# Flamingo block with routed experts: expert tiles of two halves, biases kept on the chip, and the last step's work moved among the last tiles

**Trace summary.** How to read it: one execution, slowest core, us unless ns; L and a number is a source line. 1 busy time by engine, 2 the same in 40 slices (tenths; PEclk the granted TensorE clock), 3 DMA queues, 4 the chain that set the end, 5 groups by cost and what they waited for, 6 DMA issues and landing times.

```text
span 717.0 us, 19435 instructions
## 1 busy us (share of the span) xinstructions
PE 617.0 (86%) x6856; PEld 498.2 (69%) x6856; DVE 486.2 (68%) x1361; ACT 460.3 (64%) x834; POOL 380.2 (53%) x431
## 2 busy tenths in 40 slices
PE   3589998998999999989999999899998786579750
PEld 1466676775878787878788888687877665567540
DVE  1555777868877676767776878878776642357871
ACT  5267788787877778767787777677846241265410
POOL 2001446355262727262577686757777561477473
PEclk9588999999999999999999999999999977899995
DMA  3737506324644545425446465275555466586222
GB/s 96 248 112 280 187 24 211 131 82 169 190 129 121 159 123 156 123 83 156 148 134 185 134 189 141 74 208 155 146 162 149 127 168 222 163 215 182 92 63 73
DMA packets 92063, 105.92 MB, mean 148 GB/s; under 512 B 10816, under 2 KB 60736, under 8 KB 91712
## 3 DMA queue, kind: packets, MB, share of 16 engines
q1 hardware_dynamic: 72208, 68.75, 32.0%
q10 hardware_dynamic: 12080, 20.19, 8.0%
q0 software_dynamic: 7680, 15.74, 7.7%
HBM read 62.18 MB, written 42.47 MB: 146 GB/s over the span
## 4 chain that ended last, share of the span: by engine, by line
PE 68%; issue 8%; DVE 8%; ACT 6%; POOL 5%; DMA 3%; ACTq 1%; SPq 0%; POOLq 0%; DVEq 0%
PE ps L1296 8%; PE ps L1282 7%; PE ps L1374 7%; PE ps L1321 4%; PE ps L1540 4%; PE ps L1547 4%; PE ps L1437 4%; PE ps L1419 4%; PE ps L1427 4%; PE ps L1549 4%; POOL yg L591 3%; PE ps L1353 3%; PE ps L1366 2%; PE ps L1449 2%; PE ps L1343 2%
## 5 line engine op out<-in xcount | busy, mean ns | idle before, releaser
L572 POOL DMA_INDIRECT xbin<-xs,idx x120 | 117.8, 981 | 44.0 <-issue 32.0
L1112 DVE TENSOR_REDUCE smax<-ps 128x8 f32<-128x512 f32 x128 | 87.3, 682 | 42.1 <-PE ps L1374 42.0
L591 POOL DMA_INDIRECT yg<-ybin,idy x88 | 86.8, 986 | 23.4 <-issue 21.2
L599 POOL TENSOR_TENSOR yr<-x 128x256 f32<-128x256 f32 x69 | 50.9, 740 | 89.0 <-DVE x L1148 84.1
L679 ACT ACTIVATE prT<-ps 128x512 f32<-128x512 f32 x128 | 76.0, 594 | 33.0 <-PE ps L1282 32.9
L1117 DVE TENSOR_TENSOR pr<-ps,smax 128x512 f32<-128x512 f32 x128 | 88.5, 691 | 4.4
L1282 PE MATMUL ps<-cst,pr 128*128 128x128 f32 x512 | 80.4, 280 | 2.6 <-ACT prT L679 2.6
L530 POOL TENSOR_TENSOR ve<-mv,eps_s 128x4 f32<-128x4 f32 x32 | 6.4, 198 | 142.3 <-DVE mv L975 142.2
L783 ACT ACTIVATE hb<-ps,wt 128x256 f32<-128x256 f32 x88 | 41.6, 472 | 55.6 <-PE ps L1540 47.8
L1282 PEld LDWEIGHTS ps<-cst,pr 128*128 128x128 f32 x512 | 58.9, 142 | 24.6 <-issue 17.7
L1374 PEld LDWEIGHTS ps<-kexp,qexp 64*128 64x128 f32 x1024 | 72.0, 199 | 1.9
(11 more groups left out here) (162 smaller groups left out, 1299.0 us busy)
## 6 DMA issues: line engine op xcount, KB each, us to landing
wt<-in_wcat SPq DMA_DIRECT2D x75, 320.5 KB, 3.1
xbin<-zero ACTq DMA_DIRECT2D x8, 2304.0 KB, 12.4
xr<-xbin SPq DMA_DIRECT2D x88, 128.0 KB, 2.9
ybin<-yr SPq DMA_DIRECT2D x88, 128.0 KB, 3.0
xin<-in_x SPq DMA_DIRECT2D x16, 256.0 KB, 3.5
cT<-in_ctxT SPq DMA_DIRECT2D x16, 256.0 KB
part<-in_x SPq DMA_DIRECT2D x16, 256.0 KB, 3.8
out<-part SPq DMA_DIRECT2D x16, 256.0 KB, 2.6
```

What stands on the lines that cost most here:

```text
L572: pool.indirect_dma_start(out=xbin[GROUP_OF[r] % 2], out_offset=bass.IndirectOffsetOnAxis(ap=idx[:, r, j // 2, i:i + 1], axis=0), in_=xs[: ...
L591: pool.indirect_dma_start(out=gathered(c)[:, j // 2, i, :], out_offset=None, in_=ybin[GROUP_OF[c]], in_offset=bass.IndirectOffsetOnAxis(ap ...
L1112: dve.reduce_max(smax[:, r, :], s4, AX.X).then_inc(v_max, 1)
```

**Old kernel.**

| what | value |
|---|---|
| median of three runs | 721.06 us (718.2 to 721.08) |
| the profiled execution's own time, and its span | 718.86 us, 717.0 us |
| busy TensorE, VectorE, ScalarE, GpSimd | 617.0, 486.2, 460.3, 380.2 us |
| chain that ended last, by engine | TensorE 68%, VectorE 8%, issue 8%, ScalarE 6%, GpSimd 5%, DMA 3% |
| weights of a tile, 75 loads by SyncE | 320.5 KB each, 3.1 us to landing |
| rows of a tile, 88 loads by SyncE | 128 KB each, 2.9 us to landing |
| gathers by GpSimd into one buffer | 88 of 0.99 us |

**Computes.**

```python
scores = softmax(xt @ gate_w.T); top_vals, idx = top_k(scores, 2)
xs = xt[:, None, :] * weights[:, :, None]
for e in range(8):
    mask = (idx == e)
    h = silu(xs @ w1[e].T + b1[e])
    x2 = h @ w2[e].T + b2[e]
    x3 = xs @ w3[e].T + b3[e]
    y = y + sum(x2 * x3 * mask[:, :, None], axis=1)
z = (silu(xt @ sw1.T) * (xt @ sw2.T)) @ sw3.T
out = x + tanh(g_ffn) * (y + z)
```

**Change tried.** A tile still has 256 rows, but each half of 128 rows has an expert of its own, so that a group's bins are rounded up to 128 rows for each expert; the groups need 20, 20, 20 and 16 tiles, 76 in place of 88. Each half has its own entry in the table, its own load of rows and of weights, its own up matmul, its own Silu with its own bias, and its own addition of biases. The biases b3 and b2 of all experts are loaded once, in step 2, and VectorE takes those of a half by a register that it reads from the table; the weight rows shrink from 641 to 385 floats. A weight buffer is free again once the down matmuls are done, not once the biases are added. The steps number 18 in place of 19: what the last chunk did in step 18 (shared expert, top two, its sum) now stands between the first of the remaining tiles, and the gathered chunks and the units are spread anew over them. The residual buffers are 13 in place of 14.

```diff
-NT = [2 * CHUNK * (b - a) // T + E - 1 for a, b in GROUPS]
+NT = [(2 * CHUNK * (b - a) // P + E) // TP for a, b in GROUPS]
-WROW = 5 * P + 1
+WROW = 3 * P + 1
-PARTS = 14
+PARTS = 13
-STEPS = NC + 3
+STEPS = NC + 2
-UNIT_AFTER = [min(DOWN + 2 + 4 * u, TILES - 1) for u in range(UNITS)]
+LATE_BEHIND, LATE_EVERY = 6, 4
+UNIT_AFTER = [min(DOWN + 10 + 4 * u, TILES - 1) for u in range(UNITS)]
...
+        tile_of_late = []
+        for c in late:
+            g = GROUP_OF[c]
+            ready = FIRST_TILE[g] + NT[g] - 1 + LATE_BEHIND
+            tile_of_late.append(max([ready, SUMMED + 1] + [t + LATE_EVERY for t in tile_of_late[-1:]]))
+        by_unit = [c for c, t in zip(late, tile_of_late) if t > TILES - 2]
...
             def rows_load(t):
-                row = sp.value_load(table[0:1, g, 0, j:j + 1], min_val=0, max_val=(E + 1) * CAP - T)
-                if t >= RING:
-                    sp.wait_ge(p_tx, t - RING + 1)
-                sp.dma_start(xr[:, t % RING, :, :],
-                             xbin[g % 2][bass.ds(row, T), :].rearrange("(a p) d -> p a d", p=P)).then_inc(s_xr[t % RING], 16)
+                for i in range(TP):
+                    h = TP * j + i
+                    row = sp.value_load(table[0:1, g, 0, h:h + 1], min_val=0, max_val=(E + 1) * CAP - P)
+                    if t >= RING and not i:
+                        sp.wait_ge(p_tx, t - RING + 1)
+                    sp.dma_start(xr[:, t % RING, i, :], xbin[g % 2][bass.ds(row, P), :]).then_inc(s_xr[t % RING], 16)
             def weights_load(t):
-                row = sp.value_load(table[0:1, g, 1, j:j + 1], min_val=0, max_val=(E - 1) * P)
-                if t >= WRING:
-                    sp.wait_ge(v_x32, t - WRING + 1)
-                sp.dma_start(wt[:, t % WRING, :], wcat[bass.ds(row, P), :]).then_inc(s_wt[t % WRING], 16)
+                for i in range(TP):
+                    h = TP * j + i
+                    row = sp.value_load(table[0:1, g, 1, h:h + 1], min_val=0, max_val=(E - 1) * P)
+                    if t >= WRING and not i:
+                        sp.wait_ge(p_x2, t - WRING + 1)
+                    sp.dma_start(wt[:, t % WRING, i, :], wcat[bass.ds(row, P), :]).then_inc(s_wt[t % WRING], 16)
...
+                if s == 2:
+                    sp.dma_start(b_all[:, :, :], b_rows.rearrange("(k e) -> k e", k=2).partition_broadcast(P)).then_inc(s_bias, 16)
...
-                act.activation(hb[:, t % 2, :], ps[:, bank_x(t), T:2 * T], ACT.Silu, bias=b1(t)).then_inc(a_h, 1)
+                for i in range(TP):
+                    last = act.activation(hb[:, t % 2, P * i:P * i + P], ps[:, bank_x(t), T + P * i:T + P * i + P], ACT.Silu,
+                                          bias=b1(t, i))
+                last.then_inc(a_h, 1)
...
             def tile_x3_x2(t):
-                dve.tensor_tensor(x32[:, t % 2, :, :, :], ps[:, bank_x2(t), :].rearrange("p (k a d) -> p k a d", k=2, a=TP), b32(t),
-                                  ALU.add).then_inc(v_x32, 1)
+                for i in range(TP):
+                    h = TP * j + i
+                    row = dve.value_load(table[0:1, g, 1, h:h + 1], min_val=0, max_val=(E - 1) * P)
+                    if not i:
+                        dve.wait_ge(p_x2, t + 1)
...
+                    last = dve.tensor_tensor(x32[:, t % 2, :, i, :], sums[:, :, i, :], b_all[:, :, bass.ds(row, P)], ALU.add)
+                last.then_inc(v_x32, 1)
...
             for t in range(SUMMED, TILES):
+                tile_x3_x2(t)
                 tile_out(t)
+                if t == SUMMED:
+                    top_two(NC - 1)
+                if t == DOWN:
+                    shared(NC - 1, 0)
+                if t == DOWN + 2:
+                    shared(NC - 1, 1)
+                    weights_of_all(NC - 1)
+                if t == DOWN + 3:
+                    z_add(NC - 1)
...
-                pe.matmul(ps[:, TA, T:2 * T], w1(t), xc[:, t % 4, :], start=True, stop=True).then_inc(p_g, 1)
+                for i in range(TP):
+                    last = pe.matmul(ps[:, TA, T + P * i:T + P * i + P], w1(t, i), xc[:, t % 4, P * i:P * i + P],
+                                     start=True, stop=True)
+                last.then_inc(p_g, 1)
...
                 tile_second(t)
+                if t == DOWN:
+                    shared_second(NC - 1, 0)
+                if t == DOWN + 1:
+                    shared_first(NC - 1, 1)
+                if t == DOWN + 2:
+                    shared_second(NC - 1, 1)
+                if t == DOWN + 3:
+                    z(NC - 1)
```

More of the change, by code:

```diff
@@ L87 @@
 C_STEPS = C_BASE + E
-C_LOWER = C_STEPS + CAP // T
+C_LOWER = C_STEPS + CAP // P
 C_TILE = C_LOWER + E * E
-C_END = C_TILE + NTMAX
+C_END = C_TILE + TP * NTMAX
 SC0 = 0
@@ L223, in build @@
         cnt, ntile, before = sb("cnt", [P, E]), sb("ntile", [P, E]), sb("before", [P, E])
[L224 to L227, removed]
+        over, under = sb("over", [P, E, CAP // P]), sb("under", [P, E, E])
+        past = sb("past", [P, TP * NTMAX, E])
+        texp, tfirst, trow, twt = (sb(n, [P, TP * NTMAX]) for n in ("texp", "tfirst", "trow", "twt"))
+        table = sb("table", [P, len(GROUPS), 2, TP * NTMAX], I32)
         chosen, w_in, w_out = (sb(n, [P, CT, E]) for n in ("chosen", "w_in", "w_out"))
@@ L231, in build @@
         xs = sb("xs", [P, 2, CT, D])
-        wt = sb("wt", [P, WRING, WROW])
+        wt = sb("wt", [P, WRING, TP, WROW])
+        b_all = sb("b_all", [P, 2, E * D])
         xr = sb("xr", [P, RING, TP, D])
@@ L290, in build @@
         late = [c for k in sorted(COMBINE_AT) if k >= STEPS - 2 for c in COMBINE_AT[k]]
-        early = [c for c in late if GROUP_OF[c] + 1 < len(GROUPS)]
-        last_group = [c for c in late if GROUP_OF[c] + 1 == len(GROUPS)]
+        tile_of_late = []
[4 more added lines that the diff above has]
+        by_unit = [c for c, t in zip(late, tile_of_late) if t > TILES - 2]
         def late_chunks(t):
-            return [c for i, c in enumerate(early) if min(SUMMED + 1 + 4 * i, TILES - 2) == t]
+            return [c for c, at_tile in zip(late, tile_of_late) if at_tile == t and t <= TILES - 2]
         def late_by_unit(u):
-            return [c for i, c in enumerate(last_group) if min(UNITS - 3 + 2 * i, UNITS - 1) == u]
-        b_all = qexp[:, 0, :, :, :].rearrange("p b g s -> p (b g s)").rearrange("p (k e) -> p k e", k=2)
+            return [c for i, c in enumerate(by_unit) if min(max(UNITS - 3 + 2 * (i - len(by_unit) + 3), 1), UNITS - 1) == u]
         w_all = qexp[:, 1, :, :, :].rearrange("p b g s -> p (b g s)").rearrange("p (k e) -> p k e", k=2)
@@ L306, in build @@
         s_table = sem("tables_of_all_experts_loaded")
-        TABLES_LOADED = 3 * 16
+        s_first = sem("up_weights_of_all_experts_loaded")
+        s_bias = sem("biases_of_all_experts_loaded")
+        TABLES_LOADED = 16
         LAST_ROW = P + 1
@@ L330, in build, with w1, w3, w2 @@
         ZERO_PARTS = 4
[L332 to L350, removed]
+        def w1(t, i):
+            return wt[:, t % WRING, i, 0:P]
+        def w3(t, i):
+            return wt[:, t % WRING, i, P + 1:2 * P + 1]
+        def w2(t, i):
+            return wt[:, t % WRING, i, 2 * P + 1:3 * P + 1]
+        def b1(t, i):
+            return wt[:, t % WRING, i, P:P + 1]
         def tile_group(t):
@@ L437, in tile_store, with load_table @@
                              yr[:, t % 3, :, :]).then_inc(stored(t)[0], 16)
+            def load_table(dst, src):
+                sp.wait_ge(p_s, at(NC, CB, 0))
+                sp.dma_start(dst, src).then_inc(s_table, 16)
             def step(s):
@@ L467, in step @@
                     load_residual(s - 1)
+                if s == STEPS - 1:
+                    load_table(w_all, w_rows.rearrange("p (k e) -> p k e", k=2))
                 if q + 2 in TILE_AT:
@@ L496, in _ @@
                 step(s)
[L497 to L500, removed]
             step(STEPS - 1)
@@ L507, in _ @@
                 tile_store(t)
+                if t == STORED + 1:
+                    sp.dma_start(w_first, w_up.rearrange("p (e n) -> p e n", e=E)).then_inc(s_first, 16)
                 for c in late_chunks(t):
@@ L510, in _ @@
             for u in range(UNITS):
+                if u == UNITS - 1:
+                    sp.wait_ge(v_dall, E)
+                    sp.dma_start(out[NC - 1].rearrange("p (t d) -> p t d", t=CT),
+                                 part[:, (NC - 1) % PARTS, :, :]).then_inc(s_st[NC - 1], 16)
                 for c in late_by_unit(u):
[L512 to L515, removed]
                     store(c)
@@ L789, in weights_load @@
                     act.wait_ge(v_tab, g + 1)
-                row = act.value_load(table[0:1, g, 1, j:j + 1], min_val=0, max_val=(E - 1) * P)
-                act.wait_ge(v_x32, t - WRING + 1)
-                act.dma_start(wt[:, t % WRING, 0:LAST_ROW], wcat[bass.ds(row, P), 0:LAST_ROW]).then_inc(s_wt[t % WRING], 16)
+                for i in range(TP):
```

(87 more changed lines are left out.)

**After the run.** Change in run time: +1.6%.

The changed kernel takes 731.32 us (median of four runs, 728.79 to 734.21), against 719.63 us before in the same set of runs: a ratio of 1.0165, with a 95% interval of 1.0116 to 1.0214. It is slower by 12 us, where 26 us less were forecast. The profiled execution took 734.21 us, its span is 732.2 us.

The account below looks back on a forecast made before the run. From 200 to 500 us TensorE's matmuls were taken as the bound. Net 7 us from the steps plus 25 us after them, less 4 us, made 28 us off 721, about 693; predicted 695 us, 680 to 714 in eight of ten.

Parts of the forecast that it names:

- the price of the reads: VectorE's bias halves: two reads at most 1.1 us a tile, mostly hidden in 71 idle us; 6 us on path.
- Tiles left out: Before the end of step 17: 58 tiles in place of 66, at 1.57 us each, give back 12.6 us.
- The end: From the last step on: 25 us less to the last tile, 4 us more behind it for units and gathers.
- The rival of the prediction: Register reads and doubled loads on VectorE and SyncE stand between scores: some 743 us, 777 at worst; chance of slower 0.08.

**Why the prediction was wrong.**

**The main cause.** The changed kernel is slower, 731.32 us against 719.63 us, because VectorE reads a register from the tile table ahead of each half's bias addition; without the reads it takes 696.63 us, so they cost 34.7 us. Most of that, some 25 us, is a collision that the delay sets off in six of the steps: VectorE's one-hot rows of a chunk's experts start 0.6 us later relative to GpSimd's scaling of rows (0.11 us behind its start, where it was 0.52 us ahead) and then run at the same time as it, and three operations of 0.5 us together take 2.7 us. Before the change a later operation of VectorE met the scaling, one for which ScalarE waits and TensorE does not itself. TensorE waits for the one-hot rows in its order (8.9 us in all, 0.2 us before), and its granted clock in the steps falls from 0.99 to 0.96. With one wait added, so that GpSimd starts after them, the kernel takes 705.94 us with every read in place, 25.4 us less; the last two routed chunks, whose one-hot rows met the scaling before the change too, count in that.

**The step that failed** is the price of the reads: the prediction put at most 1.1 us a tile on VectorE, held against it the 71 us for which VectorE was idle between 200 and 500 us, and put 6 us on the path, where the reads cost 34.7 us. The size of the delay was near: two halves now span 1.17 us, with some 0.4 us of reading ahead of them, where one addition took 0.69 us. The idle time was no cushion, though. VectorE's order puts the one-hot rows right behind a tile's biases, the matmuls that rank the rows stand in the middle of TensorE's order, and in the kernel before, in a step near 270 us, the last one-hot operation ended 0.01 us ahead of GpSimd's scaling. A sum over busy and idle time cannot see such a margin; the two timelines side by side can.

**Tiles left out were to give back 12.6 us in the steps; they gave nothing.** The prediction took eight tiles off, 58 in place of 66. With 88 tiles, and 24 of them remaining behind step 17 as it says itself, there were 64, so six tiles were left out, and its 1.57 us a tile make 9.4 us. Without the reads, but with the halves and the doubled loads, the steps take 425.6 us; before the change they took 421.6 us. A step with six tiles takes 35.4 us in both (255.30 to 290.74 us without the reads, 252.42 to 287.78 us before). The tiles left out are missing from the steps around the ends of two groups, and there TensorE does not stay the limit: two such steps hold eight tiles in place of eleven and take 73.7 us in place of 74.2 us, with TensorE busy for 68.5 us at a granted clock of 0.95 in place of 71.4 us at 0.98. The matmul time was priced from stretches where TensorE was full, and taken away where it was not.

**The end was right.** Forecast from the end of step 17 were 59 us in place of 84 us to the last tile and 47 us in place of 43 us behind it, 21 us less in all. Measured are 56.0 and 46.7 us, 24.3 us less. That the 695 us of the forecast is close to the 696.63 us of the kernel without the reads is luck: the forecast counts 6 us for the reads and 12.6 us gained by the tiles left out, and there the steps took 4 us more than before the change, and the end gave 25.8 us (115.6 us from the last residual sum on in place of 141.4 us), 5 us more than forecast.

**The rival of the prediction** named the reads and the doubled loads together, some 743 us if six tenths of the 1.1 us a tile showed, 777 us at worst. The reads were the half of it that held, though 731.32 us came of a collision in six steps and not of the same delay on every tile. With one load a tile in place of two for rows and for weights the kernel took 725.45 us (717.10 to 730.19, against 728.79 to 734.21 for the changed one): what the doubled loads cost stays open, between nothing and 14 us by these runs.

The reverse holds too: VectorE's reads and half additions put alone into the kernel before, with its 88 tiles and single loads, took 749.21 us against 719.42 us.

**What to carry to other kernels.**

Before an operation is lengthened on an engine with spare time, look at what stands behind it in that engine's order, and at what GpSimd does at that moment: 0.6 us of delay cost 2.2 us more by meeting a GpSimd operation. Where two engines' operations just miss each other in the trace, nothing holds them apart; a semaphore that makes the unhurried one wait costs it 0.7 us here and made the kernel 25 us faster. And price work that is left out from the stretches where it will be missing, not from those where its engine is full.

**What the runs showed of the hardware.**

VectorE's small operations on the one-hot rows (isk and isb) stretch to the length of GpSimd's when they run beside its scaling of rows (xs, 128x512) or its multiplication of a tile's results (yr, 128x256). The operations that form isk, minimum, median and maximum in ns, in the changed kernel:

```profile
L1064 DVE TENSOR_TENSOR isk<-cst,topi x30: 157/709/1523, 85.1 to 592.1; 128x32 f32<-128x32 f32 x30
```

and with one wait added, so that GpSimd scales only behind them:

```profile
L1066 DVE TENSOR_TENSOR isk<-cst,topi x30: 157/182/186, 82.0 to 569.0; 128x32 f32<-128x32 f32 x30
```

The kernel before has nearly the same maximum, 1522 ns, from its last two routed chunks, and a median of 183 ns. The Trainium skill, "SBUF — State Buffer", section "SBUF: two separate sides", says that VectorE and GpSimd share a pair of ports by an exclusive lock, also for a VectorE operation with two inputs in SBUF against a GpSimd operation that reads SBUF, and that the loser is blocked until the winner's instruction ends. The trace agrees for these two: near 280 us in the changed kernel the two isk end 0.05 us behind the end of the scaling, and isb 0.06 us behind the end of yr. It does not agree for a third: in the kernel before, GpSimd's rs (a power of 128x4 elements that it reads from SBUF) runs from 268.59 to 269.61 us, and isk and isb start and end inside it, in their usual 0.28 and 0.19 us. There the measurement decides: not every GpSimd operation that reads SBUF holds them for its whole length.

A register read from SBUF on VectorE is this group, in ns again:

```profile
L1170 DVEq TENSOR_LOAD <-table x152: 297/303/700, 206.4 to 684.3; - x152
L1170 DVEq FUSED_REGOPS  x152: 190/190/203, 207.0 to 684.6; - x152
```

The load and the arithmetic on its register take 0.49 us in VectorE's sequencer, and 0.32 us stays as a gap between the two halves; the rest of the second read runs under the first addition. The Trainium skill, "DMA: Bandwidth & Descriptors", section "Latency and other measured facts", gives a floor of about 600 ns for a `tensor_load`, without saying from which memory. The measurement differs, and decides here: the load alone has a median of 303 ns.
